# Last stage of a two-layer transformer block: token rows sent to their two experts through DRAM in place of every expert on every token

### What is the reference?

```python
def _L1_ffn_ref(hidden_states, Wg, W1, W3, W2):
    D, F, E, K = 128, 256, 8, 2
    x = hidden_states.reshape(-1, D)              # 2048 tokens
    gates = softmax(x @ Wg, axis=-1)              # [2048, 8]
    top_g, top_i = top_k(gates, K)                # two experts per token
    top_g = top_g / top_g.sum(axis=-1, keepdims=True)
    w = zeros((2048, E)).at[arange(2048)[:, None], top_i].add(top_g)
    gate_h = silu(einsum('td,edf->etf', x, W1))   # all 8 experts on all tokens
    up = einsum('td,edf->etf', x, W3)
    y = einsum('etf,efd->etd', gate_h * up, W2)
    return einsum('te,etd->td', w, y)             # weight 0 for six of the eight

x = layernorm(x + attn(x)); x = layernorm(x + expert_choice_ffn(x))
x = layernorm(x + mla_attn(x)); x = layernorm(x + _L1_ffn_ref(x))
```

### Which lines change?

Routing now also yields places. A matmul with a strictly triangular matrix of ones (`rank`) counts the tokens before each that chose the same expert; counts are padded to multiples of 128, so each batch item has at most 23 tiles of 128 rows with one expert each. GpSimd writes each token's row twice (once for each choice) with an indirect DMA to its place in `sent_rows`, together with the row number where its result goes. The tiles are read back with plain DMAs, transposed on TensorE, and put through the expert of the tile: its packed weights (384 KB) are fetched from `e_pack` by a number that SyncE reads from `owner`. The result is copied to SBUF by ScalarE and written by GpSimd with an indirect DMA to `back_rows`, two rows for each token, which are then loaded and added with the shares. At the start of the kernel the weights are packed in DRAM, and `sent_rows` is filled with zeros and dump addresses. Routing of batch item 0 moves one quad earlier, and its first sends go between the mask operations of the last quad.

```diff
 
 
-HALF_E = E1 // 2
-FFN = ([(e, n) for half in range(2) for e in range(HALF_E) for n in (2 * half, 2 * half + 1)]
-       + [(e, n) for e in range(HALF_E, E1) for n in (0, 1)]
-       + [(e, n) for n in (2, 3) for e in range(HALF_E, E1)])
-XT2_BANK = (4, 5, 7, 6)
...
+TILES = T * TOP // P + E1 - 1
+ROW = P + 1
+EW = 3 * F1
+GROUP = 4
+GROUPS = [range(t, min(t + GROUP, TILES)) for t in range(0, TILES, GROUP)]
+NG = len(GROUPS)
+LOADS = [range(0, 4), range(4, 12), range(12, TILES)]
+RING = 4
+PAIRS = (TILES + 1) // 2
+DUMP = TOP * B * T
...
+        e_pack = dram("e_pack", [E1, P, EW], F32)
+        sent_rows = [dram(f"sent_rows{b}", [TILES * P, ROW], F32) for b in range(B)]
+        back_rows = dram("back_rows", [DUMP + B * TILES * P, P], F32)
...
+            sp.wait_ge(zeros_set, 2)
+            for b in range(B):
+                sp.dma_start(sent_rows[b].rearrange("(t p) w -> p t w", p=P),
+                             blank[:, b, :, :]).then_inc(packed, 16)
+            for at, name in ((0, "w1"), (F1, "w3")):
+                sp.dma_start(e_pack[:, :, at:at + F1], a[name]).then_inc(packed, 16)
+            for m in range(F1 // P):
+                sp.dma_start(e_pack[:, :, 2 * F1 + m * P:2 * F1 + (m + 1) * P], a["w2"][:, m * P:(m + 1) * P, :]
+                             ).then_inc(packed, 16)
             for j in range(NQ // 2 - 1):
 
...
-            for e in range(E1):
-                if e >= HALF_E:
-                    sp.wait_ge(f_y, ffn_last(e - HALF_E) + 1)
-                load_ffn(e, e % HALF_E)
-            for n in range(CH):
+            sp.wait_ge(packed, 16 * (B + 2 + F1 // P))
+            def load_pair(b, q):
+                at = b * PAIRS + q
+                if at >= RING:
+                    p = at - RING
+                    sp.wait_ge(f_y, TILES * (p // PAIRS) + 2 * (p % PAIRS) + pair_tiles(p % PAIRS))
+                for t in range(2 * q, 2 * q + pair_tiles(q)):
+                    e = sp.value_load(owner[0:1, b, t:t + 1], min_val=0, max_val=E1 - 1)
+                    sp.dma_start(ring[:, 2 * (at % RING) + t % 2, :],
+                                 e_pack[bass.ds(e, 1), :, :].rearrange("o p w -> (o p) w")
+                                 ).then_inc(weights[at % RING], 16)
+            def load_tokens(b):
+                sp.wait_ge(sent_out, 16 * TOP * KT * (b + 1))
+                for k, tiles in enumerate(LOADS):
+                    rows = sent_rows[b][tiles[0] * P:(tiles[-1] + 1) * P, :]
+                    sp.dma_start(got[b][:, tiles[0]:tiles[-1] + 1, :], rows.rearrange("(t p) w -> p t w", p=P)
+                                 ).then_inc(got_in[k], 16)
+            def load_back(n):
+                for c in range(TOP):
+                    r0 = c * B * T + n * BANK
+                    i0 = n * CT % KT
+                    sp.dma_start(sent[:, n * CT // KT, c, i0:i0 + CT, 0:P],
+                                 back_rows[r0:r0 + BANK, :].rearrange("(i p) d -> p i d", p=P)).then_inc(z_in[n], 16)
+            sp.wait_ge(f_owner, 1)
+            for q in range(RING):
+                load_pair(0, q)
+            load_tokens(0)
+            for q in range(RING, PAIRS):
+                load_pair(0, q)
+            sp.wait_ge(f_owner, 2)
+            for q in range(2):
+                load_pair(1, q)
+            load_tokens(1)
+            for q in range(2, 6):
+                load_pair(1, q)
+            sp.wait_ge(y_out[0], 16 * TILES)
+            for n in range(CH // B):
+                load_back(n)
+            for q in range(6, PAIRS):
+                load_pair(1, q)
+            for n in range(CH // B):
+                sp.wait_ge(ln_x, 3 * CH + n + 1)
+                sp.dma_start(out[n * BANK:(n + 1) * BANK, :].rearrange("(i p) d -> p i d", p=P),
+                             X[:, n * CT:(n + 1) * CT, :]).then_inc(finish, 16)
+            sp.wait_ge(y_out[1], 16 * TILES)
+            for n in range(CH // B, CH):
+                load_back(n)
+            for n in range(CH // B, CH):
                 sp.wait_ge(ln_x, 3 * CH + n + 1)
                 sp.dma_start(out[n * BANK:(n + 1) * BANK, :].rearrange("(i p) d -> p i d", p=P),
...
+            def rank(b, bank):
+                pe.wait_ge(f_sel, b + 1)
+                pe.wait_ge(e_normed, NQ - 1 + b)
+                flags = sel[:, b * KT:(b + 1) * KT, :].rearrange("p i e -> p (i e)")
+                pe.matmul(banks[bank][:, 0:KT * E1], before_b[:, :], flags, start=True, stop=False, skip_group_check=True)
+                for i in range(1, KT):
+                    pe.matmul(banks[bank][:, i * E1:KT * E1], ones_b[:, :], flags[:, 0:(KT - i) * E1],
+                              start=False, stop=(i == KT - 1), skip_group_check=True)
+                for i in range(KT):
+                    mm = pe.matmul(banks[bank][:, KT * E1:(KT + 1) * E1], ones_b[:, :], flags[:, i * E1:(i + 1) * E1],
+                                   start=(i == 0), stop=(i == KT - 1), skip_group_check=True)
+                mm.then_inc(f_ranked, 1)
...
             exp_quad(NQ - 2, NQ // 2 - 1, 0, False, beside=[
-                [], [], [(0, lambda: project_first(0, 0))],
-                [(0, lambda: project_first(1, 0)), (0, lambda: project_first(0, 1))],
-                [(0, lambda: project_first(1, 1))]])
...
             exp_quad(NQ - 1, NQ // 2 - 1, 1, False, turn_maxima=False, beside=[
-                [], [(0, lambda: turn_first(0))], [(0, lambda: turn_first(1))], [(0, lambda: route_half(0, 4))], []])
-            KF = F1 // P
...
+            def turn_got(b, g):
+                at = b * NG + g
+                if g == 0 or load_of(GROUPS[g][0]) != load_of(GROUPS[g - 1][0]):
+                    pe.wait_ge(got_in[load_of(GROUPS[g][0])], 16 * (b + 1))
+                if at == 0:
+                    pe.wait_ge(exp_done, HQ * NS * NQ)
                 else:
-                    pe.wait_ge(exp_done, HQ * NS * NQ - 1 + m)
-                for w, o in ((w1, 0), (w3, 1)):
-                    mm = pe.matmul(banks[2 * m + o], w[:, k, m * P:(m + 1) * P],
-                                   XT[:, n * BANK:(n + 1) * BANK], start=True, stop=True)
+                    pe.wait_ge(got_sb, at)
+                for n, t in enumerate(GROUPS[g]):
+                    mm = pe.transpose(banks[3][:, n * P:(n + 1) * P], got[b][:, t, 0:P], ident[:, :])
+                mm.then_inc(got_full, 1)
+            def up(b, t):
+                u, g = b * TILES + t, t // GROUP
+                if t % 2 == 0:
+                    pe.wait_ge(weights[(b * PAIRS + t // 2) % RING], 16 * 3 * E0 // 4 + 16 * ring_count(b, t // 2))
+                if t % GROUP == 0:
+                    pe.wait_ge(got_sb, b * NG + g + 1)
+                if u >= 3:
+                    pe.wait_ge(f_hid, u - 2)
+                w = ring[:, 2 * ((b * PAIRS + t // 2) % RING) + t % 2, :]
+                for j in range(2 * F1 // P):
+                    mm = pe.matmul(banks[u % 3][:, j * P:(j + 1) * P], w[:, j * P:(j + 1) * P],
+                                   got_t[:, (b * NG + g) % 2, t % GROUP * P:(t % GROUP + 1) * P], start=True, stop=True)
                 mm.then_inc(f_up, 1)
 
-            def up(p):
-                for m in range(KF):
-                    ffn_up(p, m)
-            def down(p):
-                e, n = FFN[p]
-                pe.wait_ge(f_hid, KF * (p + 1))
-                if p >= 2:
-                    pe.wait_ge(f_acc, p - 1)
-                for i in range(CT):
-                    for m in range(KF):
-                        mm = pe.matmul(banks[4 + p % 2][:, i * P:(i + 1) * P], hid_f[:, p % 2, m, i * P:(i + 1) * P],
-                                       w2[:, e % HALF_E, m, :], start=(m == 0), stop=(m == KF - 1))
+            def down(b, t):
+                u = b * TILES + t
+                pe.wait_ge(f_hid, u + 1)
+                if u >= 2:
+                    pe.wait_ge(y_sb, u - 1)
+                w = ring[:, 2 * ((b * PAIRS + t // 2) % RING) + t % 2, :]
+                for m in range(F1 // P):
+                    mm = pe.matmul(banks[6 + u % 2][:, 0:P], hid_f[:, u % 3, m * P:(m + 1) * P],
+                                   w[:, 2 * F1 + m * P:2 * F1 + (m + 1) * P], start=(m == 0), stop=(m == F1 // P - 1))
                 mm.then_inc(f_y, 1)
 
-            ffn_up(0, 0)
+            def begin_tiles(b):
+                turn_got(b, 0)
+                up(b, 0)
+                up(b, 1)
+            def tile(b, t):
+                if t % GROUP == 0 and t // GROUP + 1 < NG:
+                    turn_got(b, t // GROUP + 1)
+                down(b, t)
+                if t + 2 < TILES:
+                    up(b, t + 2)
             run_all(exp_sums(NQ - 1, 1, NS - 1))
-            ffn_up(0, 1)
-            pe.wait_ge(e_normed, NQ - 1)
-            pe.wait_ge(f_max, 1)
+            pe.wait_ge(f_placed, 1)
             turn_exp(NQ - 1)
-            up(1)
-            turn_y(1, 2, 7)
-            turn_y(1, 3, 6)
-            down(0)
```

(230 more changed lines are left out.)

229 lines of the change are left out of this document (114 added, 115 removed).

### What did one profiled run look like?

The page is one execution under the profiler, slowest core; times in us unless marked ns, Lnnn a source line. Parts: engine busy times, 40 slices in busy tenths (PEclk is TensorE's granted clock), DMA queues, the critical chain, the costliest instruction groups (busy, mean ns, idle before and its releaser), DMA issues.

```text
span 1083.5 us, 17979 instructions
## 1 busy us (share of the span) xinstructions
PE 961.3 (89%) x6128; PEld 464.6 (43%) x6135; DVE 749.5 (69%) x1554; ACT 562.8 (52%) x621; POOL 354.1 (33%) x744
## 2 busy tenths in 40 slices
PE   5799999999999875799857889999999889999996
PEld 3222223223223543599724333333333335666664
DVE  7689999999997687244445977777778225654456
ACT  4479889888987322122216035455655665322232
POOL 2164345345335300478815013333333431000000
PEclk9599999999999998899955689999999989999999
DMA  5201101100200412267535221122201300001001
GB/s 199 98 2 44 45 1 44 44 24 19 83 1 2 137 29 54 61 160 189 97 88 199 94 90 46 50 86 90 73 17 44 104 2 1 1 15 44 1 1 40
DMA packets 49837, 65.45 MB, mean 60 GB/s; under 512 B 7800, under 2 KB 37848, under 8 KB 46296
## 3 DMA queue, kind: packets, MB, share of 16 engines
q1 hardware_dynamic: 43280, 58.63, 17.4%
q0 software_dynamic: 5632, 4.46, 2.9%
q10 hardware_dynamic: 864, 1.57, 0.4%
HBM read 51.74 MB, written 12.91 MB: 60 GB/s over the span
## 4 chain that ended last, share of the span: by engine, by line
PE 62%; DVE 23%; issue 7%; ACT 4%; DMA 2%; POOL 1%; DVEq 0%; SPq 0%; ACTq 0%
PE causal_ps L1243 10%; PE acc_ps L769 9%; DVE mx L518 6%; PE acc_ps L1111 6%; PE tail_ps L1057 5%; PE tail_ps L1258 5%; DVE R L1609 4%; PE causal_ps L1094 4%; PE causal_ps L967 3%; DVE tails L1615 3%; PE causal_ps L731 3%; PE tail_ps L967 2%; PE acc_ps L977 2%; PE causal_ps L742 2%; ACT EX L1476 2%
## 5 line engine op out<-in xcount | busy, mean ns | idle before, releaser
L1476 ACT ACTIVATE EX<-causal_ps 128x1024 f32<-128x1024 f32 (+1 forms) x160 | 147.0, 938 | 146.7 <-PE causal_ps L1094 145.5
L518 DVE TENSOR_REDUCE mx<-tail_ps 128x1 f32<-128x512 f32 x266 | 157.4, 633 | 39.2 <-PE tail_ps L1060 21.4
L1335 ACT ACTIVATE R<-R 128x2048 f32<-128x2048 f32 (+1 forms) x80 | 134.7, 1737 | 0.5 <-DVE R L1609 0.5
L1243 PE MATMUL causal_ps<-XT,w 128*128 128x512 f32 x256 | 115.7, 594 | 1.0 <-DVE hid_f L2033 1.0
L1094 PE MATMUL causal_ps<-QE,KE 75*128 75x512 bf16 (+3 forms) x384 | 102.6, 338 | 10.9 <-ACT EX L1476 5.5
L1057 PE MATMUL tail_ps<-KM,QM 72*128 72x512 bf16 (+1 forms) x320 | 102.2, 346 | 8.8 <-DVE mx L518 3.0
L1609 DVE TENSOR_SCALAR R<-causal_ps 128x1024 f32<-128x1024 f32 (+1 forms) x88 | 93.9, 1069 | 14.8 <-PE causal_ps L731 13.7
L1342 ACT ACTIVATE R<-R 128x1792 f32<-128x1792 f32 (+4 forms) x80 | 100.5, 1268 | 0.0
L1615 DVE TENSOR_REDUCE tails<-causal_ps 128x1 f32<-128x768 f32 (+4 forms) x96 | 92.8, 967 | 10.6 <-PE causal_ps L742 9.9
L1517 ACT ACTIVATE act_f<-causal_ps 128x512 f32<-128x512 f32 x64 | 38.1, 597 | 119.2 <-PE causal_ps L1243 119.2
L2262 POOL TENSOR_TENSOR pacer<-eps_ln 128x1 f32<-128x1 f32 x160 | 31.3, 196 | 210.0 <-ACT EX L1476 209.3
(11 more groups left out here) (306 smaller groups left out, 1618.9 us busy)
## 6 DMA issues: line engine op xcount, KB each, us to landing
QS<-q_parts SPq DMA_DIRECT2D x8, 576.0 KB
KS<-k_parts SPq DMA_DIRECT2D x24, 192.0 KB
QM<-q_parts SPq DMA_DIRECT2D x8, 576.0 KB
KM<-k_parts SPq DMA_DIRECT2D x24, 192.0 KB
QE<-q_parts SPq DMA_DIRECT2D x8, 576.0 KB
KE<-k_parts SPq DMA_DIRECT2D x24, 192.0 KB
wg<-in_wg_t SPq DMA_DIRECT2D x16, 256.0 KB
wu<-in_wu_t SPq DMA_DIRECT2D x16, 256.0 KB
```

What stands on the lines that cost most here:

```text
L518: return reduce(mx[:, par, hh, o0:o0 + step * (cnt - 1) + 1:step], scores[:, 0:cnt * w].rearrange("p (c w) -> p c w", w=w), AX.X, op, **how)
L1243: mm = pe.matmul(banks[2 * m + o], w[:, k, m * P:(m + 1) * P], XT[:, n * BANK:(n + 1) * BANK], start=True, stop=True)
L1335: act.activation(R4[:, rp, h0:h0 + 2, 0:width], R1[:, rp, h0:h0 + 2, 0:width], ACT.Square).then_inc(squared, 1)
L1476: act.activation(EX[:, rp, hh, 0:width], causal_ps[hh % 2][:, 0:width], ACT.Exp, scale=float(D) ** -0.5).then_inc(exp_done, 1)
```

### How long did it take before?

| | before |
|---|---|
| time, median of 3 (lowest, highest) | 1082.5 us (1082.13, 1085.34) |
| span of the profiled execution | 1083.5 us |
| PE busy | 961.3 us, 89% of the span |
| DVE busy | 749.5 us, 69% |
| ACT busy | 562.8 us, 52% |
| POOL busy | 354.1 us, 33% |
| bytes moved by DMA | 65.45 MB, mean 60 GB/s |
| chain that ended last | PE 62%, DVE 23%, issue 7%, ACT 4%, DMA 2%, POOL 1% |

### What was predicted before the run?

TensorE was taken to bound the old last stage, the DMA engines the new tiles. First tile at 915 us, plus 97 for tiles, 20 after the last and 5 at the start, gave 1037; predicted 1038 us, range 1015 to 1070.

### What happened to the run time?

Faster: a run takes 3.2% less time than it did.

The changed kernel takes 1049.63 us (median of four, 1047.64 to 1054.69), the kernel before 1083.92 us on the same chip. The ratio is 0.968, 95% interval 0.963 to 0.973: faster by about 34 us. The profiled span went from 1083.5 to 1048.0 us.

A forecast was written before the change was run, and what follows sets the result against it.

The forecast's parts named there:

- The first tile at 915 us: Start of the last stage: sends, their landing and the read-back delay the first tile to about 915 us.
- 2.1 us a tile, 97 us: Tile stage: with gaps each tile takes 2.1 us, 97 us in all, added to the sum.
- the DMA engines as the bound: Tile stage: weights 1.3 us, returned rows 0.45, token rows 0.25, so 2.0 us of DMA a tile.
- forecast about 1.6: TensorE in the tile stage: down 0.45, up about 0.9, transpose some 0.25 us; 1.6 a tile, 74 us in all.
- GpSimd at about 1.4 us a DMA: Sends and returns: 46 returns and 32 sends take 110 us, between 885 and about 1000; a resource that comes close.
- 20 us for the way back: After the last tile: its return, the load, two weighted adds per token tile, layernorm and store, about 20 us.
- 5 us for the start: Start of the kernel: the filling and packing cost some 5 us.
- The strongest way to be slower: Tile stage: TensorE's clock halves and fetches queue, 3.6 us a tile, 1101 us in all; slower given 0.08.

### Why was the prediction right, and which of its terms were not?

The changed kernel took 1049.6 us, forecast were 1038 with a range of 1015 to 1070: the direction was right and the time inside the range, 11.6 us above the likeliest case. The main cause of the gain is the one that was argued: TensorE, busy without a hole through the last stage, lost 64% of its expert matmuls (46 tiles of 128 rows are 5888, where eight experts on 2048 tokens are 16384). Its busy time fell from 961.3 to 881.6 us, and 32 blocks of 5.24 us, 168 us, gave way to 46 tiles in 100.4 us. Why only 34 of the 80 us came out as time is the rest of this section. In it, the **last part** is the stretch from the sixth reciprocal of the second attention to the end: 236.6 us before, 202.0 after.

- **The first tile at 915 us: 10.6 us too early.** It came at 925.6. The sum had left out what moving the routing does to the attention: its last two quads took 67.0 us in place of 58.7. The last but one, which took in item 0's routing, went from 26.1 to 33.7 us. The last should have gained by that, and it did, to 27.6 us, when all sends stood behind it; with GpSimd's sends between its masks it took 33.3, where it had taken 32.6 before. But those sends pay: without them the kernel's last part was 4.0 us longer. With item 0 routed earlier, on top of one moved wait of SyncE, the first tile came 8.7 us sooner than in the changed kernel, and the kernel took 1033.4 us.
- **2.1 us a tile, 97 us: right in size (2.18, 100.4), wrong in reason.** This step failed as argued, so its size was in part luck. I had the DMA engines as the bound, at 2.0 us a tile, with 144 GB/s for scattered rows. With 38 of the 46 weight fetches taken away the last part fell by 7.5 us, and by 6.3 us with all fetches in place and one wait moved: SyncE had waited for all of item 0's returns before it fetched the weights of item 1's later tiles. The DMA share was 0.74 to 0.78 from 950 us on. A tile in flow costs TensorE 1.45 us, as forecast about 1.6, so 46 are 67 us. Of the other 34, waits are 19 to 20: item 1's rows (5.4 us), the weights behind SyncE's misplaced wait (5.4), item 1's choice flags (4.2), item 1's normalised rows (2.8) and small ones. The rest is item 1's own transposes and router on TensorE, some 4 us, and tiles that ran slower: the first of either item, and those after the wait for weights, went at about half the clock (the first 16 matmul instructions took 3.72 and 3.75 us, against 2.02 with item 0 routed earlier).
- **GpSimd at about 1.4 us a DMA: 1.26.** The term was sized nearly right, but taken for a resource that only comes close, while it stands in the path twice. Its 16 sends, and the 5 to 8 us from the start of the last send to the first transpose, are in the chain once for each item; and then its returns trail. With the wait of SyncE moved, GpSimd had no gap left from item 1's first send to the last of 40 returns (56 DMAs in 70.6 us, 106.6 to 177.2 us into a last part of 195.7). When item 1 or item 0 was routed earlier and that first send came sooner, the end moved with it: 7.0 us gave 5.8 us, 10.5 us gave 10.9. TensorE is close behind, though: its last product ended 2 to 5 us before the last return in these kernels. With only the returns taken off GpSimd (plain DMAs from ScalarE, to fixed rows) the last part of the changed kernel fell by 2.9 us, with returns and weights both off by 10.2, to 191.8. That is less than GpSimd's full share: there the last results had landed, by an estimate, 3.5 us before SyncE loaded them, behind its stores of item 0.
- **20 us for the way back: 22.0.** Nearly right: the last product ended at 1026.0, the loads ran from 1031 to 1036, then came adds, layernorm and store to 1048.0. But by an estimate 1 to 2 us of it belong to another wait. The chain goes from the last product to item 0's last normalisation on ScalarE and VectorE (to 1030.6), to SyncE's store of it, and only then to the load of item 1's rows. Where the chain ended in GpSimd's returns instead, 17.1 to 18.0 us lay between the last return and the end; here 20.4. In those kernels the last return landed 2.2 to 3.1 us after its start; here that would be about 1029 to 1030 us, and the load began at 1031.0.
- **5 us for the start: 2 us early, unsettled at the end.** The fill and packing added alone to the kernel before gave a ratio of 1.002 (0.999 to 1.005), which holds both nothing and 5 us; its first normalisation came 2.0 us later.
- **The strongest way to be slower** (half the clock and queued fetches, 3.6 us a tile) did not happen, but its first half did in small, in the tiles at half the clock. Its sum of 1101 us also left out the 5 us of the start.

What stays open: how much of the loss from 925 to 948 us is the order in which tiles, layernorm and routing share three engines, and how much ScalarE's loads of function tables (five of 1.28 us in that stretch); no run parted them. Nor did a run move SyncE's stores of item 0 behind the load of item 1's results.

### To carry to other kernels

When work is cut by routing it, count the latency of the route before the work saved: here sending, landing and reading took 30 us for the first item and 26 for the second, beside 67 us of matmuls that remained. Move the decision (router, ranks, places) as early as its inputs allow. On top of the moved wait that was worth 10.9 us for item 0 and 5.8 for item 1, where taking a whole resource away gave 2.9 (GpSimd's returns) and 7.5 us (the weight fetches, where moving one wait gave 6.3 with all of them in place). The two did not add: both together left the last part at 186.1 us, against 184.8 with item 0's alone, since GpSimd was full from its first send of item 1 on. And look at what stands ahead of a transfer in its engine's program: a load behind a wait for something else cost 6.3 us, and with six returns ahead of the sends the routing of item 1 ahead of all tiles ended at 191.5.

### What was unexpected of the hardware?

- A scattered DMA of 128 rows of 512 B holds GpSimd for 0.96 us without accumulation, 1.59 to 1.63 with it, with 0.30 us to the next, and the 16 sends of 516-byte rows cost the same 0.96. It was 0.96 at a DMA share of 0.44 as well as at 0.78, so how full the DMA engines are did not change it. How long a send takes to land did change: from the start of the last one to the start of the read 2.3 us with the weight fetches away (share 0.43 from 965 to 980 us), and 4.2 us with them.
- After 6.5 us in which TensorE waited for item 0's rows the granted clock from 924 to 930 us was 0.57 of full speed, next to the lower of the two levels (1.2 of 2.4 GHz), and the first 16 matmul instructions took 3.72 us. In the kernel with item 0's early routing, which came to them without that wait, the clock was 1.00 (913 to 919 us) and 16 took 2.02. First the changed kernel, then that one:

```profile
925.63 3.71 PE L1362 MATMUL causal_ps<-got_t,ring 128*128 128x128 f32 x16 [0.78 <-ACT got_t L1638]
```

```profile
914.47 2.02 PE L1362 MATMUL causal_ps<-got_t,ring 128*128 128x128 f32 x16 [0.78 <-ACT got_t L1638]
```

The Trainium skill ("TensorE: Matmul & The Clock Gate", section "What's actually happening") has it that the slow state is the default and activity releases it; these rows agree. It need not be one wait for a DMA: with item 1 routed earlier TensorE waited 4.0 us for VectorE and 0.3 for the rows, and the clock was 0.52 from 937 to 941 us.
- The DMA engines carried 328 GB/s at a share of 0.98 (950 to 975 us with both items routed early and 2 returns ahead of the sends), with scattered rows of 512 B among weight rows of 3 KB, more than the 300 and 144 GB/s that the two queues gave in the first expert stage of the kernel before.
